# Key quantisation in the first part of a fused attention and mixture-of-experts kernel: the multiplication by the step moves to VectorE, and the turned keys are staged per pair of tiles

**Trace summary.** The page is one execution under the profiler, slowest core; times in us unless marked ns, Lnnn a source line. Parts: engine busy times, 40 slices in busy tenths (PEclk is TensorE's granted clock), DMA queues, the critical chain, the costliest instruction groups (busy, mean ns, idle before and its releaser), DMA issues. The chain is left out here.

```text
span 945.5 us, 21148 instructions
## 1 busy us (share of the span) xinstructions
PE 851.6 (90%) x7504; PEld 498.9 (53%) x7504; DVE 779.2 (82%) x1459; ACT 727.7 (77%) x964; POOL 407.5 (43%) x847
## 2 busy tenths in 40 slices
PE   6664777899999999989999999999999989999998
PEld 5552454455555555545555555555555555555565
DVE  4756899898998898888989898989898988989611
ACT  2564798797888888888888888878797878889722
POOL 4885553342435243433434333444343424343452
PEclk9996797599999999999999999999999999999999
DMA  5974999999999999999999999999999999999900
GB/s 178 233 148 77 184 201 156 165 178 184 179 180 190 179 178 181 175 188 172 173 189 178 188 177 182 182 178 175 187 178 177 185 181 180 177 178 187 179 14 12
DMA packets 589210, 160.44 MB, mean 170 GB/s; under 512 B 576304, under 2 KB 588080, under 8 KB 589104
## 3 DMA queue, kind: packets, MB, share of 16 engines
q1 hardware_dynamic: 584448, 151.86, 94.3%
q10 hardware_dynamic: 4656, 7.22, 2.5%
HBM read 14.30 MB, written 2.10 MB: 17 GB/s over the span
## 5 line engine op out<-in xcount | busy, mean ns | idle before, releaser
L664 ACT ACTIVATE ints<-kept,bias,s_all 128x2048 uint16<-128x2048 f32 x171 | 357.9, 2093 | 84.0 <-POOL bias L538 43.5
L842 DVE CUSTOM_DVE_ANT_0 kept<-X,zero,mx 128x1024 f32<-128x1024 f32 x256 | 327.7, 1280 | 41.7 <-DVE mx L842 30.3
L842 DVE CUSTOM_DVE_ANT_0 kept<-X,zero 128x1024 f32<-128x1024 f32 x256 | 311.5, 1217 | 27.7 <-ACT ints L664 13.5
L538 POOL TENSOR_SCALAR bias<-mx,nsq_all 128x1 f32<-128x1 f32 x256 | 68.8, 269 | 419.0 <-DVE mx L842 413.7
L1041 PE MATMUL X<-k_cols,q_cols 64*128 64x512 bf16 x512 | 202.9, 397 | 28.3 <-DVE mx L842 21.6
L1041 PE MATMUL X<-k_cols,q_swap 64*128 64x512 bf16 x512 | 202.8, 397 | 20.7 <-DVE mx L842 19.1
L664 ACT ACTIVATE early<-kept,bias,s_all 128x2048 uint16<-128x2048 f32 x85 | 177.9, 2093 | 39.3 <-POOL bias L538 24.0
L1145 PE MATMUL OB<-d_w,h_both 128*128 128x256 f32 (+1 forms) x544 | 152.2, 397 | 0.0
L1112 PE MATMUL FU<-gu_w,xn_t 128*128 128x352 f32 x384 | 137.2, 480 | 2.1 <-DVE h_both L899 2.0
L1104 PE MATMUL FG<-gu_w,xn_t 128*128 128x352 f32 x384 | 137.9, 482 | 0.0
L1058 PEld LDWEIGHTS OB<-v_rows,turns 128*128 128x128 f16 x2736 | 91.5, 96 | 87.4 <-issue 86.9
(11 more groups left out here) (139 smaller groups left out, 911.6 us busy)
## 6 DMA issues: line engine op xcount, KB each, us to landing
turns<-ints SPq DMA_TRANSPOSE x342, 3.3
k_cols<-ints SPq DMA_DIRECT2D x32, 128.0 KB, 3.1
q_swap<-q_cols SPq DMA_DIRECT2D x32, 128.0 KB, 2.7
early<-early SPq DMA_TRANSPOSE x170, 3.3
gu_w<-in_w_gate ACTq DMA_DIRECT2D x4, 528.0 KB, 7.1
gu_w<-in_w_up ACTq DMA_DIRECT2D x4, 528.0 KB, 6.8
xr<-in_ctx SPq DMA_DIRECT2D x16, 128.0 KB, 4.3
h_both<-in_x ACTq DMA_DIRECT2D x4, 512.0 KB, 5.0
```

Of the source, the lines that this page charges most:

```text
L538: pool.tensor_scalar(bias[:, U % 4:U % 4 + 1], mx[:, U % 4, 1:2], nsq_all[:, U // HEADS, U % HEADS:U % HEADS + 1], LN255, ALU.mult, ALU.ad ...
L664: act.activation(E[U % EXPS][:, :], S[U % 2], ACT.Exp, bias=bias[:, U % 4:U % 4 + 1], scale=s_all[:, t, s:s + 1], accum_out=acc_all[:, t, ...
L842: dve.tensor_tensor_reduce(out=S[U % 2][:, HALF * half:HALF * (half + 1)], in0=X[half][:, :], in1=zero[:, :].broadcast_to([P, HALF]), scal ...
```

**Starting point.**

| what | before |
|---|---|
| median of 3 runs | 948.56 us (947.72 to 950.38) |
| profiled execution, and its span | 947.31 us, span 945.5 us |
| busy, whole span | PE 90%, DVE 82%, ACT 77%, POOL 43% |
| VectorE, v integers (first step to last) | 69.60 to 76.77 us |
| GpSimd, split of the last two k tiles | 70.82 to 78.67 us |
| first scores on TensorE | 84.35 us |
| granted TensorE clock, 30 to 60, 60 to 90, 90 to 105, 105 to 130, 130 to 900 us | 1.00, 0.72, 0.77, 0.93, 0.98 |
| busy share of the DMA engines, 30 to 60 and 60 to 90 us | 0.97, 0.45 |

**Computes.**

```python
def _fq_sym(x, axis):
    s = jnp.max(jnp.abs(x), axis=axis, keepdims=True) / 127.0
    s = jnp.maximum(s, 1e-08)
    q = jnp.clip(jnp.round(x / s), -127.0, 127.0) * s
    return x + jax.lax.stop_gradient(q - x)
...
q = (x @ Wq + bq).reshape(1, B * N, H, hd)
kv = (cond @ Wkv + bkv).reshape(1, -1, 2, H, hd)
k, v = (kv[:, :, 0], kv[:, :, 1])
...
q = _fq_sym(q, axis=-1)
k = _fq_sym(k, axis=-1)      # one step per token and head
v = _fq_sym(v, axis=2)       # one step per channel, over all tokens
attn = jnp.einsum('bhqd,bhkd->bhqk', q, k)
attn = jax.nn.softmax(attn.astype(jnp.float32), axis=-1)
attn = _fq_unsigned(attn, axis=-1)
out = jnp.einsum('bhqk,bhkd->bhqd', attn, v)
...
x = x + jnp.tanh(g_xattn[0]) * attention(layernorm(x), ctx_2048)
x = x + jnp.tanh(g_ffn[0]) * experts(layernorm(x))
```

**Patch.**

- The multiplication of the k integers by their step moves from GpSimd (two operations per pair of tiles) to VectorE (one per pair), into a `k_hat` that holds two pairs.
- The staging buffers of turned k are now four, each of a pair of tiles, and lie in `kept`, which the scores use later. One placement moves a pair, so the pieces it writes are 256 columns wide and not 128.
- Turning and storing k lags five tiles (`K_LAG`) behind the projection and not four; first parts lag three and not two.
- The q of tile 0 and the eight loads of gate and up weights come three to four tiles later.
- The first half of the first scores is issued ahead of the last k tile's turn, and VectorE keeps it ahead of the v integers. These now wait until all k is split.

```diff
-        k_hat = [carve(C) for _ in range(2)]
...
-        k_turn = [carve(2 * C).bitcast(BF16).rearrange("p (j n) -> p j n", j=PAIRS) for _ in range(2)]
+        k_hat = [carve(2 * C) for _ in range(2)]
+        k_turn = [kept[:, i // 2, 4 * C * (i % 2):4 * C * (i % 2 + 1)].bitcast(BF16).rearrange(
+            "p (j n) -> p j n", j=PAIRS) for i in range(4)]
...
-            def place_k(n):
+            def place_k(i):
-                g, u = n // (TILES // 2), n % 2
-                sp.wait_ge(s_ke, n + 1)
+                g, u = i // (TILES // 4), i % 4
+                sp.wait_ge(s_ke, 2 * i + 2)
                 for e in range(2):
-                    sp.dma_start(k_cols[64 * g:64 * g + 64, e:HEADS:2, bass.ts(n % (TILES // 2), P)],
+                    sp.dma_start(k_cols[64 * g:64 * g + 64, e:HEADS:2, bass.ts(i % (TILES // 4), 2 * P)],
                                  k_turn[u][64 * e:64 * e + 64, :, :]).then_inc(s_kd[u], 16)
...
-                if n == 15:
+                if n == 17:
                     swap_q(0)
...
-            def make_hat(n):
-                u = n % 2
-                pool.wait_ge(s_ki, n // 2 + 1)
-                pool.tensor_tensor(k_hat[u].rearrange("p (h d) -> p h d", h=HEADS),
-                                   k_int[:, C * u:C * u + C].rearrange("p (h d) -> p h d", h=HEADS),
-                                   s_all[:, n, HEADS:2 * HEADS].unsqueeze(2).broadcast_to([P, HEADS, HD]),
-                                   ALU.mult).then_inc(s_kh, 1)
...
             def store_k(n):
-                u = n % 2
+                i = n // 2
                 act.wait_ge(s_kt, n + 1)
-                wait(act, s_kd[u], 32 * (n // 2))
-                act.activation(k_turn[u], OB[:, :].bitcast(BF16).rearrange(
+                wait(act, s_kd[i % 4], 32 * (i // 4))
+                act.activation(k_turn[i % 4][:, :, bass.ts(n % 2, P)], OB[:, :].bitcast(BF16).rearrange(
                     "p (j n) -> p j n", j=PAIRS), ACT.Copy).then_inc(s_ke, 1)
...
-                if 4 <= n < 12:
-                    load_gate_up(n - 4)
+                if 8 <= n < 16:
+                    load_gate_up(n - 8)
-                if n == 5:
+                if n == 8:
                     copy_x(0)
-                if 2 <= n < TILES + 2:
-                    first_part(n - 2)
-                if n >= 4:
-                    store_k(n - 4)
-                if n == 12:
+                if 3 <= n < TILES + 3:
+                    first_part(n - 3)
+                if n >= K_LAG:
+                    store_k(n - K_LAG)
+                if n == 15:
                     store_q(0)
...
             def quantise_k(i):
...
-                wait(dve, s_kh, 2 * i)
-                dve.tensor_scalar(k_int, kf, ROUND, -ROUND, ALU.add, ALU.add).then_inc(s_ki, 1)
+                chain.step(dve.tensor_scalar(k_int, kf, ROUND, -ROUND, ALU.add, ALU.add))
+                wait(dve, s_kp, 2 * i - 2)
+                dve.tensor_tensor(k_hat[i % 2].rearrange("p (t h d) -> p t h d", t=2, h=HEADS),
+                                  k_int.rearrange("p (t h d) -> p t h d", t=2, h=HEADS),
+                                  step.unsqueeze(3).broadcast_to([P, 2, HEADS, HD]), ALU.mult).then_inc(s_kh, 1)
...
             dve.wait_ge(s_dve, chain.k)
+            keep_half(0, 0)
+            dve.wait_ge(s_kp, TILES)
             chain.step(dve.tensor_reduce(v_amax[:, :], v_amax_t.rearrange("p t m -> p m t"), axis=AX.X, op=ALU.max))
...
-            for half in range(2):
-                keep_half(0, half)
+            keep_half(0, 1)
             store_v(0)
...
+                if n == TILES + K_LAG - 1:
+                    pe.wait_ge(s_qe, 1)
+                    for u in range(4):
+                        pe.wait_ge(s_kd[u], 32 * (2 if u == 0 else 1))
+                    scores(0, 0)
+                if n >= K_LAG:
+                    turn_k(n - K_LAG)
...
-            for half in range(2):
-                scores(0, half)
+            scores(0, 1)
             pe.wait_ge(s_vi, CH)
             turn_v(0)
```

More of the change, by code:

```diff
@@ L45 @@
 ROUND = 1.5 * 2.0 ** 23
+K_LAG = 5
 SLOTS = 6
@@ L221, in build @@
         s_vev = sem("v_read")
-        s_ki = sem("k_ints_made")
         s_kh = sem("k_hat_made")
@@ L237, in build @@
         s_qe = sem("q_cols_stored")
-        s_kd = [sem(f"k_cols_placed{u}") for u in range(2)]
+        s_kd = [sem(f"k_cols_placed{u}") for u in range(4)]
         s_qx = [sem(f"q_halves_swapped{i}") for i in range(2)]
@@ L361, in swap_q @@
                                  q_cols[64 - 64 * g:128 - 64 * g, :, bass.ts(t, P)]).then_inc(s_qx[t % 2], 16)
-            for n in range(TILES + 4):
+            for n in range(TILES + K_LAG):
                 if n + XRING < TILES:
                     tile_in(n + XRING)
-                if n >= 4:
-                    place_k(n - 4)
-                if n == 15:
+                if n == 17:
                     swap_q(0)
+                if n >= K_LAG and (n - K_LAG) % 2 == 1:
+                    place_k((n - K_LAG) // 2)
             def turn_ints(U, half):
@@ L429, in invert_deviations @@
                 pool.tensor_tensor(rstd[:, part, 0], vpe[:, part], expo[:, part], ALU.pow).then_inc(s_rstd, 1)
-            def make_hat(n):
-                u = n % 2
-                pool.wait_ge(s_ki, n // 2 + 1)
-                pool.tensor_tensor(k_hat[u].rearrange("p (h d) -> p h d", h=HEADS),
-                                   k_int[:, C * u:C * u + C].rearrange("p (h d) -> p h d", h=HEADS),
-                                   s_all[:, n, HEADS:2 * HEADS].unsqueeze(2).broadcast_to([P, HEADS, HD]),
-                                   ALU.mult).then_inc(s_kh, 1)
             def split_k(n):
                 u = n % 2
-                hat = k_hat[u].rearrange("p (h d) -> p h d", h=HEADS)
+                hat = k_hat[n // 2 % 2][:, C * u:C * u + C].rearrange("p (h d) -> p h d", h=HEADS)
                 rest = k_rest.rearrange("p (h d) -> p h d", h=HEADS)
@@ L466, in scale_q @@
                                    ALU.mult).then_inc(s_qr, 1)
[L468 to L475, removed]
+            for n in range(TILES):
+                if n in (0, 2, 4, 6):
                     invert_deviations(n // 2)
-                if n == 2:
+                split_k(n)
+                if n == 1:
                     normalise_x(0)
-                if n == 9:
+                if n == 10:
                     scale_q(0)
@@ L599, in first_part @@
                 u = n % 2
-                act.wait_ge(s_kh, n + 1)
+                act.wait_ge(s_kh, n // 2 + 1)
                 wait(act, s_kt, n - 1)
-                act.activation(k_pad[u][:, :, 0, :], k_hat[u].rearrange("p (h d) -> p h d", h=HEADS),
-                               ACT.Copy).then_inc(s_k1, 1)
+                act.activation(k_pad[u][:, :, 0, :], k_hat[n // 2 % 2][:, C * u:C * u + C].rearrange(
+                    "p (h d) -> p h d", h=HEADS), ACT.Copy).then_inc(s_k1, 1)
             def store_k(n):
-                u = n % 2
+                i = n // 2
                 act.wait_ge(s_kt, n + 1)
-                wait(act, s_kd[u], 32 * (n // 2))
-                act.activation(k_turn[u], OB[:, :].bitcast(BF16).rearrange(
+                wait(act, s_kd[i % 4], 32 * (i // 4))
+                act.activation(k_turn[i % 4][:, :, bass.ts(n % 2, P)], OB[:, :].bitcast(BF16).rearrange(
                     "p (j n) -> p j n", j=PAIRS), ACT.Copy).then_inc(s_ke, 1)
@@ L753, in quantise_k @@
                 dve.wait_ge(s_kj, 2 * i + 2)
-                wait(dve, s_ki, i)
+                wait(dve, s_kh, i)
                 dve.tensor_tensor(kf.rearrange("p (t c) -> p t c", t=2),
@@ L803, in round_q, with keep_half @@
                                   ROUND, -ROUND, ALU.add, ALU.add).then_inc(s_qp, 1)
+            def keep_half(U, half):
+                wait(dve, s_ex, U - 1)
+                dve.wait_ge(s_xs, 2 * U + half + 1)
+                if half == 1:
+                    dve.wait_ge(s_mr, 2 * U + 1)
+                dve.tensor_tensor_reduce(out=S[U % 2][:, HALF * half:HALF * (half + 1)], in0=X[half][:, :],
+                                         in1=zero[:, :].broadcast_to([P, HALF]), scale=1.0,
+                                         scalar=-3.0e38 if half == 0 else mx[:, U % 4, 0:1], op0=ALU.add,
+                                         op1=ALU.max, accum_out=mx[:, U % 4, half:half + 1]).then_inc(s_mr, 1)
             dve.wait_ge(s_w, 16 * N_W)
@@ L813, in _ @@
                     v_maxima(i // 2)
-                if i == 4:
+                if i == 5:
                     q_steps(0)
-                if i == 5:
+                if i == 6:
                     round_q(0)
             dve.wait_ge(s_dve, chain.k)
+            keep_half(0, 0)
+            dve.wait_ge(s_kp, TILES)
             chain.step(dve.tensor_reduce(v_amax[:, :], v_amax_t.rearrange("p t m -> p m t"), axis=AX.X, op=ALU.max))
@@ L834, in store_v @@
```

(24 more changed lines are left out.)

**Forecast.** The change acts up to the first Exp row, with VectorE pacing the loop over tiles and a chain of steps the tail; 3.5 us from the loop and 6.2 us from the tail make 9.7 us, so about 939 us, range 931 to 946.

**Outcome.** Faster: a run takes 0.93% less time than it did.

Over ten runs each, the kernel before took 947.54 us in the median (942.98 to 951.81) and the changed one 939.28 us (936.12 to 944.67). The ratio is 0.9907, with a 95% interval of 0.9879 to 0.9934: faster by 0.93%.

The account below looks back on a forecast made before the run.

Parts of the forecast that it names:

- The sum: Up to the first Exp row: 9.7 us saved in all, reaching the end nearly whole, so about 939 us.
- The loop: Loop over tiles: VectorE fills about 13 us of idle time with 5.8 us of multiplications; last pair leaves 3.5 us earlier.
- The staging wait: Loop over tiles: ScalarE's 11.5 us wait for a staging buffer should go; VectorE's 26.8 us wait for projections stands behind it.
- The end: Tail from the last pair's leaving VectorE to the first Exp row: 13.5 us in all, 6.2 us less than 19.7.
- a first part and two splits take about 4.7 us: Start of the tail, to GpSimd's last split: 4.7 us without two multiplications and slow operations, where it took 10.2 us.
- The mechanism at the end: Tail: GpSimd's operations took up to 1.6 us beside the v integers instead of 0.67 us.
- The way to the slower side: Later loads hold last placements; TensorE's clock drops in the attention, 12 us at half clock: about 952 us; slower, chance 0.08.

**Why the prediction was right in its sum, and wrong in three of its steps.**

**The main cause.** What made the kernel faster is the work taken off GpSimd at the end of the first part: the multiplication of k moved to VectorE, and the v integers put behind the last split with half of the first scores ahead of them. GpSimd's last split ended at 68.15 us and not at 78.67, and the first Exp row came 9.8 us earlier. With the staging and the loads put back, so that of the rest only the later q and the longer lag stayed, the kernel ran at 0.9907 of the time before (0.9877 to 0.9937), the ratio of the whole change. With these two parts undone, and four staging buffers, later loads, later q and the longer lag left, it ran at 0.9983 (0.9959 to 1.0007), no gain clear of noise.

**The sum.** Forecast were a first Exp row 9.7 us earlier and 939 us; the row started 9.79 us earlier and the median is 939.28 us. That the gain reaches the end nearly whole was right: 8.4 of 9.8 us are in the span. But the two terms were 3.5 us from the loop over tiles and 6.2 us from the end behind it, and they measured 6.6 and 3.2 us. Two errors of 3 us cancelled, so that the sum came out this close is luck.

**The loop, sized too small.** The prediction had about 13 us of VectorE's waiting between pairs and 5.8 us of new work in it, 7 us to gain, and let only 3.5 us of that through. The traces have 14.2 us of waiting between pairs before (26.8 less the 12.6 ahead of the first pair) and 0.1 us after, against 7.3 us of new multiplications: 6.8 us to gain, and the last pair left VectorE 6.6 us earlier. VectorE did become the engine that paces the loop, as forecast: it was busy 28.75 us between 30 and 60 us.

**The staging wait, read as worth more than it is.** That ScalarE's 11.5 us of waiting for a staging buffer would go was right. The step that failed is the link drawn from it, that VectorE's long wait for projections stands behind that one. With two one-tile buffers put back in the changed kernel ScalarE waited 9.8 us again, VectorE waited for no projection between pairs, and the loop ended only 2.3 us later. What freed VectorE's 14.2 us stays open: no single part put back returned more than 4 us of it, and neither did the staging and the loads together nor the multiplication and the end together; the longer lag was in all of these. And the four buffers cost something at the end: the scores that need the last placement start 4.8 us after the last store with a placement of a pair, and with one of a tile 3.2 us in the two variants and 3.5 us in the kernel before.

**The end, sized too large.** The step that failed is "a first part and two splits take about 4.7 us", from the last pair's leaving VectorE to GpSimd's last split: it priced the work of these steps and not the chain that feeds them. Measured were 6.3 us, with the operations of GpSimd's last two splits at 0.67 us as forecast. A first part (on ScalarE) waits until the turn two tiles earlier (on TensorE) has left the buffer, and turns and ScalarE's stores share one bank; that loop takes 2.5 us a tile, a turn at 1.03 us instead of 0.62, with the granted clock down (0.55 between 60 and 75 us). Two more terms were missing: 1.7 us in which the v integers stood behind the first half of the scores, and 1.1 us until the second half was there, 0.4 of them for the last placement, which was to run hidden beside the v integers. The last split itself held nobody any more: the first half of the scores started at 67.95 us, the split ended at 68.15, and the last turn then stood behind a store until 68.97. The 10.2 us of the kernel before, too, held more than the two multiplications and slow operations named for them: for 1.2 us GpSimd was still at the splits of the pair before (rounding ended at 68.44 us, the products began at 69.66). The v integers were shorter than priced, 5.6 us and not 7.2, with GpSimd idle beside them. So 6.3, 1.7, 5.6, 1.1, then 1.3 for the second half and 0.5 to the Exp row: 16.5 us, where 13.5 were forecast.

**The mechanism at the end**, that GpSimd's splits and VectorE's v integers slow each other, was right. With the v integers beside the splits again, GpSimd's operations took 1.5 to 1.65 us, the last split came 10.5 us behind the multiplication and not 6.3, and the time went to 0.9942 of the time before (0.9921 to 0.9963). That variant also put the first half of the scores back behind all of k; the two were not tried apart. With the multiplication on GpSimd alone put back, the last split ended 4.5 us later and the time was 0.9960 (0.9935 to 0.9985). With both put back, two of GpSimd's products that take 1.20 us took 3.16 us.

The Trainium skill's "SBUF — State Buffer", in "Who interferes with whom", says that VectorE and GpSimd share one port pair, that a tensor_scalar in a two-port mode holds it for the whole instruction, and that the other engine blocks. The trace agrees: an operation of 0.67 us takes 1.5 us beside v steps of 1.57 us; in which mode these run is in no row.

**The way to the slower side**, late weight loads that hold the last placements and a clock that drops once more in the attention, did not come: the last placement took 4.8 us with late loads and with early ones, and the clock from 130 us on was 0.98 before and after. No row gives its 12 us at half clock, and its 952 us leave about 1 us for a kept placement wait, where the two one-tile buffers put back cost 3.4 us of the first Exp row's start. The clock was lower between 60 and 90 us (0.58, before 0.72); the end of the first part paid for it in the turns, 1.03 us each.

**What stays open.** The later q and the longer lag were in every variant and were not tried apart, so what they add to the two decisive parts is not known. What the place of the loads is worth was not settled: with the early loads put back alone, the first Exp row came 4.3 us later in the one trace, the time moved by 0.07%. And the 3.0 us of the first Exp row's start between the whole change and the kernel with staging and loads put back are seen in the trace only.

**What to carry to other kernels.**

Price the end of a stage by its longest chain through all engines, one tile's period times the tiles still under way, and not by the work of the engine that is being relieved. A wait that a profile shows in one stage is worth only what the next stage lets through: with four staging buffers, later loads, later q and the longer lag 11.5 us of waiting went away and the loop ended 4.6 us earlier, but with the multiplication back on GpSimd and the end in its old order no gain clear of noise reached the time. Keep long VectorE passes over SBUF away from the moment in which GpSimd is on the chain that everyone waits for.

**What the runs showed of the hardware.**

- VectorE pays as well when it runs beside GpSimd: a v step of 1.23 to 1.28 us alone took 1.57 to 1.68 us beside the splits with the end in its old order. The new multiplication, with two inputs in SBUF, took 1.04 us the five times that a split operation was under way at its start and 0.69 us the three times that none was (0.91 us in the mean, 0.72 were priced); once a split operation started 0.07 us behind it, and then that one took 1.15 us and not 0.67. The same section of the Trainium skill's "SBUF — State Buffer" names a VectorE instruction with two SBUF inputs as one that contends with a GpSimd instruction that reads SBUF; these rows agree.
- Twice the bytes in twice as wide pieces do not take twice as long: the scores that need the last placement started 3.2 us after its store with pieces of 128 columns of one tile (3.5 us in the kernel before), and 4.8 us with pieces of 256 columns of a pair.
- In the changed kernel TensorE's turns of k, each behind a wait of about 1.5 us, went from 0.62 to 1.03 us at 61.8 us; between 60 and 75 us the granted clock was 0.55 in the mean, which is mostly the lower of its two levels (1.2 GHz), after 1.00 between 45 and 60 us with TensorE busy 10.9 of 15 us.
